# Fills issued ahead, units at slot 7, a reordered last phase, and tile stores from ScalarE's queue in a mixture-of-experts block

## The diff under test

Fills of phase 1 are issued by SyncE while phase 0 runs (after tiles 8 and 12), the spare-row fills of all phases early; the fills of phases 2 and 3 stay at their phase's start. The expert numbers and rows of a phase's first tiles are read ahead of the waits for fills and dispatch. Units start 7 slots into a phase instead of 9. `yt` of phases 0 to 2 is stored by ScalarE's queue, four slots after the tile's transpose, not by SyncE's. TensorE starts the tiles after the first half's table, not after the second's. In phase 3 four token tiles are gathered ahead of the first scatter, the others one per three tiles (before: one per two), the adds come every sixth tile (before: every fourth), and the first output stores leave among the loads.

```diff
-    STORE_LAG = 8
+    FINAL, OUT_AT, EARLY = 6, 16, 4
-    AFTER = 9
+    AFTER = 7
# SyncE
-            def fill_ends(phase):
-                if phase == 0:
-                    sp.wait_ge(s_dvc, 1)
-                    sp.wait_ge(s_const, 1)
-                sp.wait_ge(s_end, phase + 1)
-                for e in range(0, E, 4):
-                    for row in rows_of(sp, ends, phase, e, e + 4):
-                        sp.dma_start(xs[phase][bass.ds(row, P), :], fill[:, :]).then_inc(s_fill[phase], 16)
+            def fill_spare(phase):
                 sp.dma_start(xs[phase][DUMP:ROWS, :].rearrange("(t p) d -> p t d", p=P),
                              fill[:, :].unsqueeze(1).to_broadcast([P, SPARE, DW])).then_inc(s_fill[phase], 16)
+            def fill_ends(phase, experts):
+                for row in rows_of(sp, ends, phase, experts.start, experts.stop):
+                    sp.dma_start(xs[phase][bass.ds(row, P), :], fill[:, :]).then_inc(s_fill[phase], 16)
-                        fill_ends(phase)
-                        sp.wait_ge(s_row, phase + 1)
-                        sp.wait_ge(s_eid, phase + 1)
-                        if phase == 0:
-                            sp.wait_ge(s_wc, 2)
-                        sp.wait_ge(s_fill[phase], 16 * (E + 1))
-                        sp.wait_ge(s_disp[phase], 16 * TH * K)
-                    if k % 4 == 0:
-                        in_rows = list(rows_of(sp, row0, phase, k, min(k + 4, SH)))
-                        experts = list(experts_of(sp, n))
-                    load(n, in_rows[k % 4])
-                    copy_w1(n, experts[k % 4])
-                m = n - STORE_LAG
-                if 0 <= m < 3 * SH:
-                    store(m)
+                if k == 0:
+                    if phase >= 2:
+                        sp.wait_ge(s_end, phase + 1)
+                        for q in QUARTERS:
+                            fill_ends(phase, q)
+                    sp.wait_ge(s_row, phase + 1)
+                    sp.wait_ge(s_eid, phase + 1)
+                if k % 4 == 0:
+                    in_rows = list(rows_of(sp, row0, phase, k, min(k + 4, SH)))
+                    experts = list(experts_of(sp, n))
+                if k == 0:
+                    if phase == 0:
+                        sp.wait_ge(s_wc, 2)
+                    sp.wait_ge(s_fill[phase], 16 * (E + 1))
+                    sp.wait_ge(s_disp[phase], 16 * TH * K)
+                load(n, in_rows[k % 4])
+                copy_w1(n, experts[k % 4])
+                if n in (8, 12):
+                    if n == 8:
+                        sp.wait_ge(s_end, 2)
+                    fill_ends(1, QUARTERS[(n - 8) // 4])
+                if n in (16, 18, 20):
+                    fill_spare(n // 2 - 7)
+                u = (n - 3 * SH - OUT_AT) // FINAL
+                if n >= 3 * SH + OUT_AT and (n - 3 * SH - OUT_AT) % FINAL == 0 and u < HU:
+                    store_out(u)
# GpSimd
+                for j in range(EARLY):
+                    if s == TILE_SLOT[3 * SH] + j:
+                        gather(1, j // PT, j % PT)
-                        m = n - 3 * SH - 1
-                        if m >= 0 and m % 2 == 0 and m // 2 < TH:
-                            gather(1, m // 2 // PT, m // 2 % PT)
+                        j = EARLY + (m - 1) * PT // FINAL
+                        if m >= 1 and (m - 1) * PT % FINAL == 0 and j < TH:
+                            gather(1, j // PT, j % PT)
# ScalarE
+            def store(n):
+                act.wait_ge(s_y, n + 1)
+                act.dma_start(ys[n // SH][n % SH * P:(n % SH + 1) * P, :], yt[:, n % YB, :]).then_inc(s_st[n % YB], 16)
                 for n in tile_at(s, 1):
                     hidden(n)
+                for n in tile_at(s, 4):
+                    if n < 3 * SH:
+                        store(n)
# TensorE
-            pe.wait_ge(s_row, 2)
+            pe.wait_ge(s_row, 1)
# VectorE
-                    m = n - 3 * SH - 4
-                    if m >= 0 and m % 4 == 0 and m // 4 < HU:
-                        combine_gathered(1, m // 4)
+                    m = n - 3 * SH
+                    if m >= 4 and (m == 4 or m % FINAL == 0) and m // FINAL < HU:
+                        combine_gathered(1, m // FINAL)
```

More of the change, by code:

```diff
@@ L317, in copy_w1 @@
                 sp.dma_start(w1t[:, n % WB, :], W1s[:, :, :].rearrange("p e f -> p (e f)")[:, bass.ds(e * F, F)]).then_inc(s_w1t[n % WB], 16)
-            def store(n):
-                sp.wait_ge(s_y, n + 1)
-                sp.dma_start(ys[n // SH][n % SH * P:(n % SH + 1) * P, :], yt[:, n % YB, :]).then_inc(s_st[n % YB], 16)
             def load_y(u):
@@ L353, in _ @@
-            for u in range(HU):
+            QUARTERS = [slice(e, e + 4) for e in range(0, E, 4)]
+            sp.wait_ge(s_dvc, 1)
+            sp.wait_ge(s_const, 1)
+            fill_spare(0)
+            sp.wait_ge(s_end, 1)
+            for q in QUARTERS:
+                fill_ends(0, q)
+            for n in range(TILES):
+                phase, k = n // SH, n % SH
+                if k == 0:
+                    if phase >= 2:
+                        sp.wait_ge(s_end, phase + 1)
+                        for q in QUARTERS:
+                            fill_ends(phase, q)
[20 more added lines that the diff above has]
+                    store_out(u)
+                    out_stored = u + 1
@@ L354, in _ @@
+            for u in range(out_stored, HU):
                 store_out(u)
@@ L488, in _ @@
                 waiting = waiting[1:]
+                for j in range(EARLY):
+                    if s == TILE_SLOT[3 * SH] + j:
+                        gather(1, j // PT, j % PT)
                 for n in tile_at(s, 4):
-                    if n >= 3 * SH:
+                    m = n - 3 * SH
+                    if m >= 0:
                         scatter_y(n)
-                        m = n - 3 * SH - 1
-                        if m >= 0 and m % 2 == 0 and m // 2 < TH:
-                            gather(1, m // 2 // PT, m // 2 % PT)
+                        j = EARLY + (m - 1) * PT // FINAL
+                        if m >= 1 and (m - 1) * PT % FINAL == 0 and j < TH:
+                            gather(1, j // PT, j % PT)
         @block.scalar
@@ L768, in query @@
                 wait(pe, s_slot, ranked("q", u))
-                if u == HU:
-                    pe.wait_ge(s_row, 3)
+                if u % HU == 0:
+                    pe.wait_ge(s_row, u // HU + 2)
                 M.matmul(bank[3][:, 0:PT * P], wq[:, :], N["xT"][:, u % 2, :], start=True, stop=True).then_inc(s_q1, 1)
@@ L1179, in _ @@
                 for n in tile_at(s, 4):
-                    m = n - 3 * SH - 4
-                    if m >= 0 and m % 4 == 0 and m // 4 < HU:
-                        combine_gathered(1, m // 4)
+                    m = n - 3 * SH
+                    if m >= 4 and (m == 4 or m % FINAL == 0) and m // FINAL < HU:
+                        combine_gathered(1, m // FINAL)
+                        combined = m // FINAL + 1
+            for u in range(combined, HU):
+                combine_gathered(1, u)
             for u in range(HU, UNITS):
```

## What the kernel has to compute

```python
def ffn(x):                                   # 8 experts, two per token
    logits = x @ router_w + router_b
    scores, idx = top_k(logits, 2); gates = softmax(scores)
    # sum over the two chosen experts e: gate * (relu(x @ W1[e] + b1[e]) @ W2[e] + b2[e])
def attn(x):                                  # linear attention, 16 heads of 8
    q = elu(x @ Wq + bq) + 1; k, v = split((x @ Wd + bd) @ Wu + bu); k = elu(k) + 1
    context = einsum('bthd,bthe->bhde', k, v)
    out = einsum('bthd,bhde->bthe', q, context) / (einsum('bthd,bhd->bth', q, k.sum(1)) + 1e-6)
    return out @ Wo + bo
x = x + 0.5 * ffn(layernorm(x))
x = x + attn(layernorm(x))
x = x + 0.5 * ffn(layernorm(x))
```

## Where the time went without the edit

| | |
|---|---|
| time, median of 3 runs | 570.59 us (569.34 to 572.47) |
| the profiled execution's own time | 574.01 us |
| its span | 570.9 us |
| mean granted TensorE clock | 0.939 of full speed |
| busy: TensorE, GpSimd, VectorE, ScalarE | 433.2, 302.1, 228.6, 220.9 us |
| first tile's transpose in phases 0, 1, 2, 3 | 68.13, 158.56, 300.48, 441.14 us |

### One profiled run, no edit

How to read it: one execution, slowest core, us unless ns; L and a number is a source line. 1 busy time by engine, 2 the same in 40 slices (tenths; PEclk the granted TensorE clock), 3 DMA queues, 4 the chain that set the end, 5 groups by cost and what they waited for, 6 DMA issues and landing times.

```text
span 570.9 us, 11722 instructions
## 1 busy us (share of the span) xinstructions
PE 433.2 (76%) x3259; PEld 409.1 (72%) x3259; DVE 228.6 (40%) x976; ACT 220.9 (39%) x565; POOL 302.1 (53%) x363
## 2 busy tenths in 40 slices
PE   3407399998388798899859889889993969867850
PEld 3406299998388798889859779888982958767750
DVE  7690711111012487655441258866451112121216
ACT  4205044443133466554313346665641323333310
POOL 5687677300005787155750587716674167777730
PEclk9999999999878999998987999999997889999985
DMA  8983477665456653243735565214454565565607
GB/s 209 278 257 100 134 245 229 204 197 171 124 172 193 187 174 93 62 132 117 220 117 190 180 210 154 85 62 149 155 185 127 181 195 165 166 191 165 201 23 217
DMA packets 95753, 94.36 MB, mean 165 GB/s; under 512 B 13090, under 2 KB 68424, under 8 KB 95692
## 3 DMA queue, kind: packets, MB, share of 16 engines
q1 hardware_dynamic: 87278, 76.57, 43.2%
q0 software_dynamic: 8416, 17.06, 10.3%
HBM read 28.12 MB, written 25.03 MB: 93 GB/s over the span
## 4 chain that ended last, share of the span: by engine, by line
PE 39%; POOL 25%; issue 12%; DMA 10%; DVE 7%; SPq 4%; ACT 2%; DVEq 0%; POOLq 0%
POOL y_units L462 13%; PE bank L738 12%; PE bank L729 12%; POOL slot_rows L413 6%; POOL expert_rows_by_token L470 4%; DMA xg<-slot_rows 3%; PE bank L653 3%; DMA y_units<-expert_rows,result_i 2%; DVE X L1094 2%; PE bank L722 2%; PE bank L642 1%; PE bank L816 1%; POOL rs_a L448 1%; PE bank L760 1%; DMA expert_rows<-yt 1%
## 5 line engine op out<-in xcount | busy, mean ns | idle before, releaser
L738 PE MATMUL bank<-W2s,hT 128*128 x1248 | 177.3, 287 | 30.2 <-DVE yt L1074 27.2
L738 PEld LDWEIGHTS bank<-W2s,hT 128*128 128x128 f32 x1248 | 161.3, 201 | 37.3 <-issue 35.9
L729 PE MATMUL bank<-xT,w1t 128*128 128x128 f32 x1248 | 177.6, 289 | 0.0
L729 PEld LDWEIGHTS bank<-xT,w1t 128*128 128x128 f32 x1248 | 164.4, 205 | 0.0
L462 POOL DMA_INDIRECT y_units<-expert_rows,result_i x96 | 93.5, 974 | 124.2 <-DMA expert_rows<-yt 69.4
L413 POOL DMA_INDIRECT slot_rows<-XN,slot_i x128 | 126.7, 990 | 51.1 <-issue 36.6
L1074 DVE TENSOR_TENSOR yt<-bank,b_all 128x128 f32<-128x128 f32 x156 | 45.5, 291 | 241.4 <-PE bank L738 226.2
L548 ACT ACTIVATE hT<-bank 128x512 f32<-128x512 f32 x156 | 93.2, 597 | 105.1 <-PE bank L729 103.9
L543 ACT ACTIVATE xT<-bank 128x128 f32<-128x128 f32 x156 | 43.4, 278 | 161.3 <-PE bank L722 157.8
L722 PE MATMUL bank<-ident,xg 128*128 128x128 f32 x156 | 45.8, 294 | 33.7 <-DMA xg<-slot_rows 30.0
L1094 DVE SCALAR_TENSOR_TENSOR X<-y_units,gate,X 128x128 f32<-128x128 f32 x128 | 39.3, 348 | 44.4 <-DMA y_units<-expert_rows,result_i 37.2
(11 more groups left out here) (147 smaller groups left out, 416.2 us busy)
## 6 DMA issues: line engine op xcount, KB each, us to landing
w1t<-W1s SPq DMA_DIRECT2D x156, 256.0 KB
xg<-slot_rows SPq DMA_DIRECT2D x156, 66.0 KB, 1.9
expert_rows<-yt SPq DMA_DIRECT2D x117, 64.0 KB
slot_rows<-fill SPq DMA_DIRECT2D x32, 66.0 KB, 1.9
X<-in_L_attn_x_dram SPq DMA_DIRECT2D x8, 256.0 KB, 4.4
y_units<-in_L_ffn_W_dram SPq DMA_DIRECT2D x2, 1024.0 KB
slot_rows<-XN,slot_i POOLq DMA_INDIRECT x128, 3.8
out_dram<-X SPq DMA_DIRECT2D x16, 128.0 KB
```

The lines of the kernel that those rows point to most:

```text
L729: last = M.matmul(bank[1 + n % 2][:, c * P:(c + 1) * P], w1t[:, n % WB, c * P:(c + 1) * P], xT[:, n % 2, :], start=True, stop=True)
L738: last = M.matmul(o, hT[:, n % 2, c * P:(c + 1) * P], w[:, bass.ds(e * F + c * D, D)], start=(c == 0), stop=(c == FC - 1))
```

## A guess before measuring

The prediction took TensorE to pace 156 expert tiles, broken at three phase borders, with GpSimd bounding the last phase. Gains of 14, 2.5, 2, 3, 14 and 7 us were taken as 42: 570.6 - 42 + 4, about 532 us, between 518 and 547.

## Timing with the edit

The edit saved 6.8% of the run time.

The changed kernel takes 532.36 us (median of four runs, 530.82 to 534.29) against 571.53 us before (four runs, one more than in the table above): a ratio of 0.932, 95% interval 0.927 to 0.937. The forecast was 532 us. The profiled execution has a span of 529.1 us (570.9 before), 41.8 us less.

The account below looks back on a forecast made before the run.

Parts of the forecast that it names:

- half-clock work: First phase border, TensorE behind the gap: work at half clock goes, about 2.5 us gained.
- SyncE's time late in phase 0: Late in phase 0: taking the stores off SyncE, 0.59 us each, removes its brakes on TensorE, 2 us gained.
- the wait for the second half's table: TensorE no longer waits for the second table before its tiles: 3 us gained.
- the first border's 14 us: First phase border: fills issued during phase 0 remove the gap from the y at 144.3 to TensorE's tile at 158.56.
- The earlier gathers: Gathers start after 10 us, not 17.6; with earlier units and table reads, phases 1 and 2 each end about 7 us sooner.
- The units two slots earlier: Phases 1 and 2: counted with gathers and table values read ahead, 14 us together; no size of its own.
- The last phase: Phase 3: GpSimd is full, its 71 operations stay; they start some 7 us sooner, and that is the gain.
- ScalarE's 4 us: ScalarE: some 15 stores at 0.59 us raise 24.83 busy of 40 us to 34; 4 us taken back.

## Review

### Why the prediction was right, and where its reasons were not

**The main cause.** The kernel got 39 us faster (571.5 to 532.4 us) chiefly because the results of the tiles are stored by ScalarE, four slots behind a tile's transpose, and no longer by SyncE, eight tiles late. With the stores put back on SyncE and all else as changed, it took 562.7 us: 30 of the 39 us were gone. With the stores moved alone, in the kernel before, it took 545.9 us. The rest of the change brought 9 us without the moved stores and 13.5 us on top of them.

**How the store acts.** Phases 1 to 3 begin with GpSimd's gathers of the phase before, and the first gather waits for that phase's last store. GpSimd then works from the first gather through the units to the last scatter, and the next phase's first tile, or the end of the kernel, waits for that scatter. A late store is thus paid at every border. Call VectorE's write of a tile's `yt` its y. With ScalarE's stores merely four slots later the kernel took 554.4 us, 22 us more; the three waits from a phase's first y to its first gather, 3.7, 4.2 and 6.2 us in the changed kernel, had grown by 23.6 us together. The other side is SyncE's own time. With the stores back on it, the first y of phase 1 came 13.0 us later, and the three waits grew by 17.1 us: 30.1 us in all.

**The total** was forecast as 532 us and measured as 532.4 us, but that exactness is luck: its terms missed in opposite directions. Between the two profiles, 15.8 us were won until the first y of phase 1 (forecast: 14 for the fills, 2.5 for half-clock work behind them, 2 for SyncE's time late in phase 0 and 3 for the wait for the second half's table, 21.5 in all), 19.8 us from there to the first y of phase 3 (forecast: 14), 6.6 us to the last scatter (forecast: 7), and ScalarE gave back nothing that the traces show (forecast: 4). The forecast's gains add up to 42.5 us, which it took as 42.

**The step that failed** is the one that put the first border's 14 us down to the fills being issued ahead. The 14 us were read from a y at 144.3 us to TensorE's transpose at 158.56 us; but TensorE worked on until 147.6 us and was idle for 10.95 us. With the eight region fills back at the border and the rest as changed, the kernel took 534.0 us, 1.6 us more and within the spread of the runs. SyncE, freed of the stores, reached these fills 9.6 us before TensorE needed the new phase's first tile, and left a gap of 5.1 us between two y where the changed kernel has 2.2 us; as fills in phase 0 also cost TensorE there (2.2 us), little was left to win.

From the last y ahead of the gap to the first y of phase 1 the kernel before took 19.0 us, with the stores moved alone 13.0 us, with only the region fills back at the border 8.9 us, and the changed kernel 5.9 us. So of the 13.0 us won there the moved stores account for 5.9 and the place of the region fills for 3.0; the other 4.1 us go to the rest, in which the spare-row fill issued ahead and the table values read ahead are the work at the border, and no run takes these two apart. Where SyncE still had the stores, the fills ahead went with a longer phase 0: its last y ahead of the gap came at 155.3 us, against 147.8 us in the kernel before.

**The two small terms beside it.** The half-clock work was read rightly: before, behind the 10.95 us of idle TensorE, the granted clock was 0.50, the lower of its two levels, from 158.5 to 162.5 us, and a tile's W1 product took 1.71 us; after, it is 1.00 from 140 to 152 us, across the border, and the product takes 0.89 us. SyncE's time late in phase 0 was sized too small: with the stores moved alone, the last y ahead of the gap came 4.8 us sooner than before.

**The earlier gathers** were right as a mechanism and too small as a term. The forecast had a first gather some 10 us behind a phase's first transpose in place of 17.6 us, with stores that still wait behind the next phase's first tiles; the trace shows that order, at the first border 10.0 us, and the wait from first y to first gather fell from 9.4, 8.3 and 9.6 us to 3.7, 4.2 and 6.2 us. A further 10.1 us came between a phase's first gather and the next phase's first y (133.2 and 132.1 us before, 127.1 and 128.1 us after). No one part owns these: the stretches took 128.6 and 126.6 us with the stores back on SyncE, 128.9 and 130.8 us with the stores moved alone, and 130.2 and 128.1 us with the units two slots later. The units two slots earlier, which the forecast took in with the gathers, were worth 3.5 us when undone (535.9 us), and part of that may be the spread of the runs.

**The last phase** was right in the main: GpSimd's 71 transfers (32 gathers and 39 scatters) set it. But only 3.4 of the 6.6 us are the earlier start that the forecast named. The other 3.2 us lie inside the stretch from its first gather to its last scatter, 90.6 us after and 93.8 us before, where the forecast had nothing to win because GpSimd was full. It was full in the 40 us that were read; at the end of the kernel before it still waited for each of the last five tiles, by up to 2.37 us. With the old order of gathers and adds put back, TensorE and VectorE finished their last tile 15.8 us later, GpSimd's stretch took 94.3 us, and the time moved by 1.6 us (534.0 us). TensorE had the larger busy share throughout (79%, and 75% for its weight loads, against GpSimd's 57%), and yet its being done 10 us ahead of the last scatter bought next to nothing. The Trainium skill, Perfetto Trace Analysis, section Identifying the Most-Contended Engine, says to optimise the engine of highest occupancy first, with TensorE's headroom judged by its floating-point work against the peak or by its weight loads. This trace does not bear that out in the last phase, where in one stretch of 40 us TensorE's weight loads take 34.65 us and GpSimd's busy time of 30.67 us becomes 40 with the 0.3 us that stand between its transfers.

**ScalarE's 4 us** were wrong: each store was priced at the 0.59 us that it takes on SyncE behind another issue. On ScalarE it took 0.33 us and ran beside the activation ahead of it, starting 0.01 us after that one's start, and the next activation waited for TensorE. The Trainium skill, DMA: Bandwidth & Descriptors, section Rules for kernel authors, says that issuing from several engines gives no bandwidth and only saves issue time. The landings at the first border are too few to test the first half (2.04 and 3.45 us for a store from SyncE, 1.72 to 2.15 us for one from ScalarE). The second half is too narrow for this case: with no store on SyncE, the store's place in ScalarE's order alone was worth 22 us.

**The second half's table**, for which TensorE now waits at the first unit of phase 1 and no longer ahead of its tiles, was forecast at 3 us and brought 1.0 us at the first y: TensorE started 1.9 us sooner and then waited 1.80 us for its second tile's load.

### What to carry to other kernels

Look for work that a slow engine needs at its start and that sits late in another engine's ordered list: where each phase waits for that engine, four slots of lag in the stores cost 22 us over three borders. An issuing engine that is short of time turns every other job in its list into a gap, so undo the candidates one by one before crediting the job that the chain names: the eight region fills stood in a 15 us gap and, with the stores off that engine, were worth 1.6 us, within the spread of the runs. A stretch belongs to the engine whose busy time and gaps between instructions fill it, whatever the busy shares say; but a stretch that is full says nothing of the end of its phase, where the same engine may wait.

### What the runs showed that I had not expected

A transfer that ScalarE issues runs beside its own activation: 117 of them, 0.33 us each in the rows shown, left no wait behind them there, and ScalarE's busy time stayed as it was (220.9 us before, 221.9 us after). And of two lists that held the same transfers, the one with the eight region fills spread through phase 0 was slower by 2.2 us up to the last y ahead of the border than the one with them at the end of it (145.03 and 142.86). Why is open. A slow load does not tell the two apart: each has, between the spare-row fills that both issue in phase 0, a load that took over 5 us to land (5.09 us in the first, 5.49 us in the second), where the loads at the borders took 1.7 to 2.9 us. The other three kernels with spare-row fills in phase 0 and stores on ScalarE have one too (5.24 to 5.46 us), and the chain of the kernel with the stores moved alone, whose spare-row fills stay at the borders, has none.
